# Linear attention in a macaron block: where tile t-1's summed rows are transposed within the slot of tile t

## The chip, the cores and the metric

One core of one Trainium2 chip runs the whole block in one launch. The metric is the device time of that launch in microseconds; the median of three runs of the kernel before is 2226.52 us (2219.89 to 2227.61).

## The reference

The block is half a feed-forward part (attention with 16 heads and a mixture of 8 experts), a linear-attention layer, and the same feed-forward part again, each behind a layer norm and added to x. The change is inside the linear-attention layer alone. There x is 8 batches of 512 tokens by 256, with 8 heads of 64 and segments of 64 tokens; per segment:

```python
sq = jax.nn.elu(q_s) + 1.0
att_mem = sq @ mem / (sq @ z)
sk = jax.nn.elu(k_s) + 1.0
mem = mem + jnp.einsum('bhlk,bhlv->bhkv', sk, v_s)
z = z + sk.sum(axis=-2, keepdims=True).transpose(0, 1, 3, 2)
att_dot = jax.nn.softmax(jnp.einsum('bhik,bhjk->bhij', q_s, k_s) * scale, axis=-1)
att = att_dot @ v_s
att = gate * att_mem + (1.0 - gate) * att
```

and at the end `out = att @ Wo`. All of it is float32.

## The kernel before

The linear-attention pass (`attention_pass`, from L1246) is written by hand for each engine; nothing schedules it. Each engine walks the same list of slots, one for each tile of 128 tokens (two segments): eight batches b of four tiles t. Four slots ahead of the first batch only prepare it, one behind the last only finishes it. Engines meet at semaphores, and each engine takes its instructions in the order in which the code is written.

A slot does three things at once. It computes tile t itself: `score` (L1646, q times k), the softmax on VectorE and ScalarE, `recall` (L1662, what the memory gives) and `turn_probabilities` (L1675, eight transposes of the softmax's rows). It finishes tile t-1: `weigh` (L1682, probabilities times v), `add_up` on VectorE (L1550 to L1552, gate and sum into `AT`), `turn_out` (L1691, four transposes of `AT` into PSUM bank `OB`), ScalarE's copy of `OB` to `attT` (L1435), `project_out` (L1697, eight matmul records, times Wo) and `put_out` on VectorE (L1558). And it makes parts of the next batch, in four places A, B, C and D of the slot (`PLACES`): "hsT" are transposes of the normed x, "qk" and "v" projections (four matmul records of 512 columns, L1719 and L1723), "sk" transposes of the features of k (L1729), "mem" the segment sums (L1737). They go through a ring of three PSUM banks, which ScalarE (`evacuate`) or VectorE (`memories`) empties.

For "qk" items the features follow: VectorE takes `low` = min(x, 0) (L1566), ScalarE its exponential (`exponentials`, L1420), VectorE adds them up (L1575). TensorE's order in a slot is: score, weigh, A, recall, B, turn_out, C, turn_probabilities, project_out, D. ScalarE's is: the softmax's exponential (L1426), exponentials of the last D, evacuate A and B, exponentials of A, copy to `attT`, exponentials of B, evacuate C, the two copies of `PBT` (L1444), exponentials of C, evacuate D. Batch 7 has no next batch, so in its slots all places but one item of A in the first are empty.

`OB` is one bank: the sum of `project_out` is written into the bank that the copy to `attT` has read, so project_out waits for that copy (`attT_ready`).

Of the kernel before, what the change touches and what calls it, by code (L numbers as in the profile page):

```python
# [1245 lines left out]
def attention_pass(nc, new_sem, tag, xr, ys, x_out, bank, ident, w, load, routing,  # L1246
# [42 lines left out]
    def count(kind, i, n):  # L1289
        return n * COUNT[kind] + i + 1  # L1290
# [5 lines left out]
    with ExitStack() as ctx:  # L1296
# [51 lines left out]
        @block.sync  # L1348
        def _(sp):
            def load_x(a):  # L1350
                sp.dma_start(X[a % XB][:, :, :], xr[a].rearrange("(t p) d -> p t d", p=P)).then_inc(x_loaded[a % XB], 16)

            load_x(0)
            load(sp, la_loaded)
            for a in range(1, XB):
                load_x(a)
            for b in range(B):
                sp.wait_ge(y_ready, (b + 1) * T)
                sp.dma_start(x_out[b].rearrange("(t p) d -> p t d", p=P), X[b % XB][:, :, :]).then_inc(y_stored, 16)
                sp.wait_ge(y_stored, (b + 1) * 16)  # L1360
                if b + XB < B:
                    load_x(b + XB)
# [25 lines left out]
        @block.scalar  # L1388
        def _(act):
            def root(a):  # L1390
                ln_root(act, ve, lg, rs, var_ready, log_ready, rs_ready, a)

            def evacuate(b, t, place):
                for item in items(b, t, place):
                    kind, i, n = item
                    if kind == "mem":
                        continue
                    act.wait_ge(filled[kind], count(*item))
                    source = RING[AT_RING[item] % 3]
                    if kind == "hsT":  # L1400
                        act.activation(hsT[:, i, :], source, ACT.Copy).then_inc(drained[kind], 1)
                    if kind == "qk":
                        act.activation(qk[n % 2][:, (PAIRS + i) % QK, :], source, ACT.Copy).then_inc(drained[kind], 1)
                    if kind == "v":

                        wait(act, l_filled, (n - 1) * T)
                        act.activation(V[n % 2][:, i, :, 0:DK], source.rearrange("p (h v) -> p h v", v=DK),
                                       ACT.Copy).then_inc(drained[kind], 1)
                    if kind == "sk":

                        if i == 0:
                            wait(act, filled["mem"], n * U)
                        act.activation(sk[:, i, :], source, ACT.Copy).then_inc(drained[kind], 1)

            def exponentials(b, t, place):
                for item in items(b, t, place):
                    kind, i, n = item
                    if kind == "qk":
                        act.wait_ge(low_ready, count(*item))
                        act.activation(low[:, i % 2, :], low[:, i % 2, :], ACT.Exp).then_inc(ex_ready, 1)  # L1420

            def slot(b, t):
                g, before = tile(b, t), tile(b, t - 1)
                if g is not None:
                    act.wait_ge(s_ready, g + 1)
                    act.activation(SS[:, g % 2, :, :], SS[:, g % 2, :, :], ACT.Exp, scale=SCALE).then_inc(e_ready, 1)  # L1426
                if (b, t) != SLOTS[0]:
                    exponentials(*((b, t - 1) if t else (b - 1, T - 1)), "D")
                evacuate(b, t, "A")
                evacuate(b, t, "B")  # L1430
                exponentials(b, t, "A")
                if before is not None:
                    act.wait_ge(attT_filled, before + 1)
                    wait(act, o_filled, before)
                    act.activation(attT[:, :, :].rearrange("p c i -> p (c i)"), OB, ACT.Copy).then_inc(attT_ready, 1)  # L1435
                exponentials(b, t, "B")
                evacuate(b, t, "C")
                if g is not None:
                    for half in range(2):
                        act.wait_ge(pbT_filled, g * 2 + half + 1)  # L1440
                        if half == 0:

                            wait(act, l_filled, g)
                        act.activation(PBT[:, half * PAIRS:(half + 1) * PAIRS, :].rearrange("p h i -> p (h i)"),  # L1444
                                       LB[half], ACT.Copy).then_inc(pbT_ready, 1)
                exponentials(b, t, "C")
                evacuate(b, t, "D")
                if t == 2 and b + 2 < B:
                    root(b + 2)

            act.preload_act_table_set(LN_TABLE)
            root(0)
            act.wait_ge(la_loaded, 80)
            act.activation(w["gate"][:, :], w["gate"][:, :], ACT.Exp, scale=-1.0).then_inc(gate_exp, 1)
            act.wait_ge(init, INIT)
            for b, t in SLOTS:
                slot(b, t)
# [175 lines left out]
        def _(pe):  # L1633
# [67 lines left out]
            def make(b, t, place):  # L1701
                for item in items(b, t, place):
                    kind, i, n = item
                    at = AT_RING[item]
                    to = RING[at % 3]
                    if at >= 3:
                        held = ORDER[at - 3]
                        pe.wait_ge(drained[held[0]], count(*held))
                    if kind == "hsT":
                        pe.wait_ge(hs_ready, n + 1)  # L1710
                        for tt in range(T):
                            last = pe.transpose(to[:, tt * P:(tt + 1) * P], HS[:, tt, i * P:(i + 1) * P], ident[:, :])
                    if kind == "qk":
                        if i == 0:
                            pe.wait_ge(drained["hsT"], (n + 1) * DC)
                        weight = w["la_k"] if i < PAIRS else w["la_q"]
                        pair = i % PAIRS
                        for c in range(DC):
                            last = pe.matmul(to, weight[:, c, pair * P:(pair + 1) * P], hsT[:, c, :],  # L1719
                                             start=(c == 0), stop=(c == DC - 1))  # L1720
                    if kind == "v":
                        for c in range(DC):
                            last = pe.matmul(to, hsT[:, c, i * P:(i + 1) * P], w["la_v"][:, c, :],  # L1723
                                             start=(c == 0), stop=(c == DC - 1))
                    if kind == "sk":
                        if i == 0:
                            pe.wait_ge(sqk_ready, n * QK + PAIRS)
                        for pair in range(PAIRS):
                            last = pe.transpose(to[:, pair * P:(pair + 1) * P],  # L1729
                                                sqk[n % 2][:, PAIRS + pair, i * P:(i + 1) * P], ident[:, :])  # L1730
                    if kind == "mem":
                        tt, rows = i // 2, slice((i % 2) * LSEG, (i % 2 + 1) * LSEG)
                        pe.wait_ge(drained["v"], count("v", tt, n))
                        pe.wait_ge(drained["sk"], count("sk", tt, n))
                        for h in range(H):
                            pair, one = h // 2, h % 2
                            last = pe.matmul(to[one * DK:(one + 1) * DK, pair * VW:(pair + 1) * VW],  # L1737
                                             sk[rows, tt, h * DK:(h + 1) * DK], V[n % 2][rows, tt, h, :], start=True, stop=True)
                    last.then_inc(filled[kind], 1)

            def slot(b, t):
                g, before = tile(b, t), tile(b, t - 1)
                if g is not None:
                    score(g)
                if before is not None:
                    weigh(before)
                make(b, t, "A")
                if g is not None:
                    recall(g)
                make(b, t, "B")  # L1750
                if before is not None:
                    turn_out(before)
                make(b, t, "C")
                if g is not None:
                    turn_probabilities(g)
                if before is not None:
                    project_out(before)
                make(b, t, "D")
# [224 lines left out]
```

## Time and profile before

| what | value |
|---|---|
| median of three runs | 2226.52 us |
| the profiled execution | 2226.73 us |
| its span | 2225.0 us |
| TensorE busy in the span | 1844.2 us (83%) |
| VectorE | 1480.0 us (67%) |
| ScalarE | 932.0 us (42%) |
| linear-attention slots that the change touches | 27, between about 906 and 1262 us |
| one batch of four slots there | 53.5 us |

The kernel is three stages in a row, and the linear attention is the middle one, from about 864 to 1325 us. Only what happens in it matters here. A batch's four slots repeat from batch to batch within a few hundredths of a microsecond, so one batch (about 1107 to 1161 us) stands for all. "Busy" of TensorE is modelled from its instructions, so an instruction that waits for its operand with others in flight can still look busy; distances between starts tell more. A timeline row gives the start, the duration over all its instructions, the engine, the line, and in brackets the idle time before it.

### The profile page before, as it was taken

The page shows a single profiled execution, that of the slowest core. Times are in us where ns is not written, and L with a number is a line of the kernel's source. Part 1 is how long each engine was busy: PE and PEld are TensorE (multiplying, and loading weights), DVE is VectorE, ACT ScalarE, POOL GpSimd, SP SyncE. Part 2 cuts the span into 40 slices and gives each one's busy share as a digit, 9 for nine tenths or more (in the row PEclk, how much of TensorE's full clock was granted, in tenths as well). Part 3 has the DMA queues.
Part 4 walks back from the last instruction along what each step waited for, and adds up shares of the span by engine and source line. Part 5 has one row for each costly group of instructions (what it writes and reads, how often), then busy time and mean ns, then how long its engine had stood idle before and what let it go on. Part 6 is the DMA issues. An engine that isn't in the chain of part 4 may idle for free. (4 is left out here: it accounts for less than half of the span.)

```text
span 2225.0 us, 40905 instructions
## 1 busy us (share of the span) xinstructions
PE 1844.2 (83%) x12392; PEld 1023.6 (46%) x12393; DVE 1480.0 (67%) x3529; ACT 932.0 (42%) x1694; POOL 553.3 (25%) x640
## 2 busy tenths in 40 slices
PE   1899999999759994999999963899999998499930
PEld 1443333332259982677766641233333332299920
DVE  2578898888244444888888653888888883354433
ACT  0146666666512222444444410266666667122200
POOL 2221233331122214211110001223333311322256
PEclk9789999999979996999999975799999999699965
DMA  8326333321022223111110015344333220122245
GB/s 197 62 50 136 70 57 70 72 57 21 11 76 71 71 70 128 32 39 39 39 39 11 11 41 107 63 91 118 66 64 69 59 31 13 59 74 71 71 141 184
DMA packets 154622, 153.21 MB, mean 69 GB/s; under 512 B 20364, under 2 KB 145036, under 8 KB 154124
## 3 DMA queue, kind: packets, MB, share of 16 engines
q1 hardware_dynamic: 113600, 98.95, 19.7%
q10 hardware_dynamic: 30636, 27.21, 4.5%
q0 software_dynamic: 10240, 25.18, 4.0%
q8 instruction: 82, 1.34, 0.2%
q14 instruction: 64, 0.52, 0.1%
HBM read 86.60 MB, written 58.20 MB: 65 GB/s over the span
## 5 line engine op out<-in xcount | busy, mean ns | idle before, releaser
L590 DVE TENSOR_REDUCE f_M<-bank 128x1 f32<-128x512 f32 x1024 | 672.6, 685 | 179.9 <-PE bank L868 170.1
L498 ACT ACTIVATE f_PT<-bank 128x512 f32<-128x512 f32 x1024 | 571.0, 595 | 282.8 <-PE bank L885 277.9
L868 PE MATMUL bank<-f_KS,f_QS 96*128 96x512 bf16 x1024 | 404.2, 401 | 59.4 <-DVE f_M L590 27.1
L885 PE MATMUL bank<-f_QS,f_KS 99*128 99x512 bf16 x1024 | 392.5, 387 | 45.1 <-ACT f_PT L498 31.4
L885 PEld LDWEIGHTS bank<-f_QS,f_KS 99*128 99x128 bf16 x1024 | 99.6, 99 | 422.5 <-ACT f_PT L498 316.8
L895 PE MATMUL bank<-f_PT,f_V 128*32 128x512 f32 x2048 | 271.3, 603 | 0.0
L868 PEld LDWEIGHTS bank<-f_KS,f_QS 96*128 96x128 bf16 x1024 | 101.5, 100 | 179.6 <-DVE f_M L590 110.6
L1129 PE MATMUL bank<-f_room,f2m_gT 128*128 x568 | 136.2, 383 | 0.2 <-issue 0.2
L1129 PE MATMUL bank<-f_room,f1m_gT 128*128 x568 | 135.9, 383 | 0.1
L427 POOL DMA_INDIRECT routed_rows<-f_AO,f_rows_i x128 | 124.5, 973 | 42.0 <-issue 42.0
L1065 ACT ACTIVATE f2m_gT<-f2m_hb 128x512 f32<-128x512 f32 x71 | 44.7, 630 | 154.9 <-DVE f2m_hb L1086 154.9
L1065 ACT ACTIVATE f1m_gT<-f1m_hb 128x512 f32<-128x512 f32 x71 | 44.7, 630 | 154.7 <-DVE f1m_hb L1086 154.7
L1129 PEld LDWEIGHTS bank<-f_room,f2m_gT 128*128 128x128 f32 x568 | 103.7, 193 | 11.8 <-issue 0.6
L1129 PEld LDWEIGHTS bank<-f_room,f1m_gT 128*128 128x128 f32 x568 | 103.7, 193 | 11.7 <-issue 0.5
L399 POOL TENSOR_TENSOR f_xr<-f_hs,f_half 128x1024 f32<-128x1024 f32 x16 | 30.3, 1892 | 249.4 <-DVE f_hs L100 233.6
L424 POOL TENSOR_TENSOR f_pool_carrier<-f_zero 128x1 f32<-128x1 f32 x16 | 3.1, 193 | 333.3 <-issue 174.6
L1053 POOL COPY f2m_w1t<-folded_w 128x512 f32 x71 | 43.5, 613 | 156.9 <-PE bank L1118 150.5
L1053 POOL COPY f1m_w1t<-folded_w 128x512 f32 x71 | 43.5, 613 | 156.6 <-PE bank L1118 150.1
L1086 DVE TENSOR_TENSOR f2m_hb<-bank,b 128x512 f32<-128x512 f32 x71 | 49.1, 692 | 44.6 <-PE bank L1118 44.6
L1086 DVE TENSOR_TENSOR f1m_hb<-bank,b 128x512 f32<-128x512 f32 x71 | 49.1, 692 | 43.8 <-PE bank L1118 43.8
L895 PEld LDWEIGHTS bank<-f_PT,f_V 128*32 128x32 f32 x2048 | 44.2, 108 | 73.3 <-ACT f_PT L498 42.0
L1118 PE MATMUL bank<-f1m_xT,f1m_w1t 128*128 128x128 f32 x568 | 76.8, 280 | 0.0
(254 smaller groups left out, 2929.7 us busy)
## 6 DMA issues: line engine op xcount, KB each, us to landing
f_QS<-q_parts SPq DMA_DIRECT2D x192, 64.0 KB
f_KS<-k_parts SPq DMA_DIRECT2D x168, 64.0 KB
expert_rows<-f1m_y ACTq DMA_DIRECT2D x71, 128.0 KB, 1.8
expert_rows<-f2m_y ACTq DMA_DIRECT2D x71, 128.0 KB, 1.7
xr<-f_xr SPq DMA_DIRECT2D x16, 512.0 KB, 3.1
f_room<-in_L_ffn_w SPq DMA_DIRECT2D x2, 4096.0 KB, 21.9
q_parts<-f_q SPq DMA_DIRECT2D x16, 384.0 KB, 2.5
k_parts<-f_k SPq DMA_DIRECT2D x16, 384.0 KB, 2.5
```

What stands on the lines that cost most here:

```text
L399: pool.tensor_tensor(XR[:, :, :], HS[:, :, :], half[:, :].unsqueeze(2).to_broadcast([P, T, D]), ALU.mult).then_inc(xr_half, 1)
L427: pool.indirect_dma_start(out=xs, out_offset=bass.IndirectOffsetOnAxis(ap=rows_i[:, t, n:n + 1], axis=0), in_=AO[par][:, t, :], in_offset= ...
L498: act.activation(PT[:, i % 8, :], SCE[i % 2][:, :], ACT.Exp).then_inc(probs_ready, 1)
L590: dve.tensor_reduce(M[:, t, h:h + 1], SCM[(a * SC + i) % 3][:, :], AX.X, ALU.max).then_inc(scm_drained, 1)
L868: pe.matmul(SCM[(a * SC + i) % 3][:, :], QS[par][0:K_MAX, h, t * P:(t + 1) * P], KS[par][0:K_MAX, h, :], start=True, stop=True).then_inc(s ...
L885: pe.matmul(SCE[i % 2][:, :], KS[par][0:K_EXP, h, t * P:(t + 1) * P], QS[par][0:K_EXP, h, :], start=True, stop=True).then_inc(sce_filled, 1)
L895: pe.matmul(PVB[hq * PV_W:(hq + 1) * PV_W, :], V[par][:, t, head(q, hq), :], PT[:, i % 8, :], start=(t == 0 and q % 2 == 0), stop=(t == T ...
L1053: pool.tensor_copy(W1[:, buf, :], w["w1"][:, ds(e * F, F)]).then_inc(w1_ready, 1)
L1065: act.activation(GT[:, buf, :, :], Hb[:, buf, :, :], ACT.Gelu).then_inc(gT_ready, 1)
L1086: dve.tensor_tensor(Hb[:, buf, :, :], HB[buf].rearrange("p (f t) -> p f t", t=P), w["b1"][:, ds(e * FC, FC)].unsqueeze(2).to_broadcast([P, ...
L1118: last = pe.matmul(HB[buf][:, f * P:(f + 1) * P], W1[:, buf, f * P:(f + 1) * P], XT[:, buf, :], start=True, stop=True)
L1129: last = pe.matmul(OB[buf][:, 0:D], GT[:, buf, f, :], w["w2"][:, ds(e * (FC * D) + f * D, D)], start=(f == 0), stop=(f == FC - 1))
```

## The change

On TensorE `turn_out` of the tile before moves from between B and C to behind C. On ScalarE the copy to `attT` moves behind the exponentials of B and the evacuation of C. VectorE's, GpSimd's and the DMA queue's orders are the same.

```diff
@@ scalar: slot(b, t)
                 exponentials(b, t, "A")
+                exponentials(b, t, "B")
+                evacuate(b, t, "C")
                 if before is not None:
                     act.wait_ge(attT_filled, before + 1)
                     wait(act, o_filled, before)
                     act.activation(attT[:, :, :].rearrange("p c i -> p (c i)"), OB, ACT.Copy).then_inc(attT_ready, 1)
-                exponentials(b, t, "B")
-                evacuate(b, t, "C")
@@ tensor: slot(b, t)
                 make(b, t, "B")
+                make(b, t, "C")
                 if before is not None:
                     turn_out(before)
-                make(b, t, "C")
```

ScalarE in a slot t = 2, before: the copy to `attT` stands between the exponential of `low` (item of place A) and the copy of C's item from its bank to `la_qk`.

```order
L1413 ACTIVATE la_sk<-bank 128x512
L1420 ACTIVATE la_low<-la_low 128x512
L1435 ACTIVATE la_attT<-bank 128x512
L1403 ACTIVATE la_qk<-bank 128x512
L1444 ACTIVATE la_PBT<-bank 128x512 x2
```

The same slot with the change (the line of the copy is now L1437):

```order
L1413 ACTIVATE la_sk<-bank 128x512
L1420 ACTIVATE la_low<-la_low 128x512
L1403 ACTIVATE la_qk<-bank 128x512
L1437 ACTIVATE la_attT<-bank 128x512
L1444 ACTIVATE la_PBT<-bank 128x512 x2
```

One copy from PSUM now stands ahead of the copy to `attT`. In a slot t = 0 it is an exponential and a copy, as the next two pieces show, before and then with the change.

```order
L1403 ACTIVATE la_qk<-bank 128x512
L1435 ACTIVATE la_attT<-bank 128x512
L1420 ACTIVATE la_low<-la_low 128x512
L1403 ACTIVATE la_qk<-bank 128x512
L1444 ACTIVATE la_PBT<-bank 128x512 x2
```

```order
L1403 ACTIVATE la_qk<-bank 128x512
L1420 ACTIVATE la_low<-la_low 128x512
L1403 ACTIVATE la_qk<-bank 128x512
L1437 ACTIVATE la_attT<-bank 128x512
L1444 ACTIVATE la_PBT<-bank 128x512 x2
```

TensorE in a slot t = 2 (L1729 is B's item, L1719 C's, L1691 `turn_out`, L1675 `turn_probabilities`, L1697 `project_out`), as a difference:

```order
 L1662 MATMUL bank<-la_MEM,la_sqk 64x65 x16
 L1729 MATMUL bank<-ident,la_sqk 128x128 x4
+L1719 MATMUL bank<-la_hsT,la_q 128x512 x2
 L1691 MATMUL bank<-ident,la_AT 128x128 x4
-L1719 MATMUL bank<-la_hsT,la_q 128x512 x2
 L1675 MATMUL bank<-ident,la_PB 128x128 x8
 L1697 MATMUL bank<-la_o,la_attT 128x256 x4
```

Between `turn_out` and `project_out` stood C's item and `turn_probabilities`; now only `turn_probabilities` does. (Such a row counts instructions of the program; a float32 matmul leaves two records in the trace, a transpose one.)

## Rows read from the trace of the kernel before

**Rows 1.** Windows: width, busy us of PE, PEld, DVE, ACT, POOL, clock, DMA
```profile
906.00:1262.00 356.00, 354.19 (x3901) 247.53 (x3900) 298.96 (x741) 157.29 (x292) 41.81 (x45) 1.00 0.10 31
1260.00:1280.00 20.00, 16.92 (x228) 14.05 (x228) 13.68 (x32) 6.79 (x12) 0.00 (x0) 0.86 0.01 2
```

**Rows 2.** Waits, 906 to 1262 us, engines PE and DVE: total, times, longest
```profile
PE bank L1719 <- DVE la_MEM L1585: 1.8, 6, 0.3
...
DVE la_mx L1511 <- PE bank L1646: 34.2, 27, 2.4
```

**Rows 3.** Timeline of TensorE, slot t = 2
```profile
1143.67 1.04 PE L1675 MATMUL bank<-ident,la_PB 128*128 128x128 f32 x8
...
1146.42 1.88 PE L1723 MATMUL bank<-la_v,la_hsT 128*128 128x512 f32 x4
```

**Rows 4.** Timeline of ScalarE, slot t = 2
```profile
1143.42 0.63 ACT L1420 ACTIVATE la_low<-la_low 128x512 f32<-128x512 f32 x1 [1.11 <-DVE la_low L1566]
1143.96 0.58 ACT L1435 ACTIVATE la_attT<-bank 128x512 f32<-128x512 f32 x1
1144.43 0.59 ACT L1403 ACTIVATE la_qk<-bank 128x512 f32<-128x512 f32 x1
```

**Rows 5.** Timeline of TensorE, slot t = 1
```profile
1127.90 1.99 PE L1723 MATMUL bank<-la_v,la_hsT 128*128 128x512 f32 x4
1129.73 0.60 PE L1691 MATMUL bank<-ident,la_AT 128*128 128x128 f32 x4
1130.16 1.88 PE L1723 MATMUL bank<-la_v,la_hsT 128*128 128x512 f32 x4
1131.88 1.04 PE L1675 MATMUL bank<-ident,la_PB 128*128 128x128 f32 x8
...
1134.48 0.60 PE L1729 MATMUL bank<-ident,la_sqk 128*128 128x128 f32 x4
```

**Rows 6.** Timeline of ScalarE, slot t = 1
```profile
1129.92 0.60 ACT L1407 ACTIVATE la_V<-bank 128x512 f32<-128x512 f32 x1 [1.94 <-PE bank L1723]
...
1131.46 0.59 ACT L1435 ACTIVATE la_attT<-bank 128x512 f32<-128x512 f32 x1
```

**Rows 7.** Timeline of TensorE, slot t = 3
```profile
1157.44 1.09 PE L1675 MATMUL bank<-ident,la_PB 128*128 128x128 f32 x8
...
1160.16 0.60 PE L1729 MATMUL bank<-ident,la_sqk 128*128 128x128 f32 x4
```

**Rows 8.** Timeline of ScalarE, slot t = 3
```profile
1157.70 0.58 ACT L1435 ACTIVATE la_attT<-bank 128x512 f32<-128x512 f32 x1
```

**Rows 9.** Timeline of TensorE, slot t = 0
```profile
1114.67 0.60 PE L1691 MATMUL bank<-ident,la_AT 128*128 128x128 f32 x4
...
1116.82 1.04 PE L1675 MATMUL bank<-ident,la_PB 128*128 128x128 f32 x8
...
1119.43 1.88 PE L1719 MATMUL bank<-la_hsT,la_k 128*128 128x512 f32 x4
```

**Rows 10.** Timeline of ScalarE, slot t = 0
```profile
1116.48 0.63 ACT L1420 ACTIVATE la_low<-la_low 128x512 f32<-128x512 f32 x1 [0.53 <-DVE la_low L1566]
1117.02 0.60 ACT L1403 ACTIVATE la_qk<-bank 128x512 f32<-128x512 f32 x1
```

**Rows 11.** Timeline of TensorE, gaps ahead of the first changed slot
```profile
899.68 0.66 PE L1712 MATMUL bank<-ident,la_hs 128*128 128x128 f32 x4 [0.52 <-DVE la_MEM L1585]
...
904.62 1.04 PE L1675 MATMUL bank<-ident,la_PB 128*128 128x128 f32 x8
```

**Rows 12.** Timeline of TensorE, batch 7 (nothing to make)
```profile
1275.55 1.97 PE L1675 MATMUL bank<-ident,la_PB 128*128 128x128 f32 x8 [1.93 <-DVE la_PB L1528]
1277.31 3.62 PE L1697 MATMUL bank<-la_o,la_attT 128*128 128x256 f32 x8
```

**Rows 13.** Timeline of the pass's last tile, TensorE and ScalarE
```profile
1321.24 0.60 ACT L1435 ACTIVATE la_attT<-bank 128x512 f32<-128x512 f32 x1 [6.46 <-PE bank L1691]
...
1321.89 3.43 PE L1697 MATMUL bank<-la_o,la_attT 128*128 128x256 f32 x8 [0.69 <-ACT la_attT L1435]
```

## The prediction, made blind

> **What bounds the kernel now.** I read the split of the span first, then windows over the linear-attention pass, then its waits, then the timelines of TensorE and ScalarE slot by slot. The page's chain of waits only covers the last stage, so it says nothing here. The change touches 27 slots: (b, t) from (0, 1) to (6, 3). Slot (0, 0) has no tile before it, and batch 7 has nothing in C, so nothing moves there. These slots lie between 906 and 1262 us, where TensorE is busy 354.19 of 356 us at a granted clock of 1.00, its 2.4 GHz level [rows 1]. The only wait of TensorE that the profile names there is for VectorE's memory sum, 1.8 us in six pieces [rows 2]. VectorE waits for TensorE's score in every one of the 27 slots, 34.2 us together [rows 2]. So TensorE sets the pace and VectorE starts each slot afresh from the score: what VectorE does in a slot, and what ScalarE does behind it, stands at a fixed distance from the score.
>
> One wait doesn't show as idle time. In slot t = 1 the distance from the first transpose of turn_probabilities to the first instruction behind project_out is 1134.48 - 1131.88 = 2.60 us [rows 5], in t = 0 it is 1119.43 - 1116.82 = 2.61 [rows 9]. The same instructions take 1146.42 - 1143.67 = 2.75 us in t = 2 [rows 3] and 1160.16 - 1157.44 = 2.72 in t = 3 [rows 7]. In these two the copy to attT is the late one: from its start to the end of project_out it is 1146.42 - 1143.96 = 2.46 us [rows 3, 4] and 1160.16 - 1157.70 = 2.46 [rows 7, 8]. I use that as a rule of this kernel: what stands behind project_out starts at the later of (turn_probabilities' start + 2.60) and (the copy's start + 2.46). So already now 0.15 and 0.12 us are lost there, and every delay of the copy to attT in t = 2 and t = 3 goes straight to TensorE.
>
> **The change part by part.** No instruction is added or removed.
>
> 1. TensorE's turn_out goes behind C. It could win something only if TensorE now waited for AT, and no such wait is in the 27 slots [rows 2]. So the gain of waiting later is zero.
>
> 2. Its place among the matmuls. A projection behind transposes takes 1131.88 - 1130.16 = 1.72 us, one in front of transposes behind matmuls 1129.73 - 1127.90 = 1.83 [rows 5]. One such border goes and one moves; a gain or a loss of up to 0.11 per slot, 3.0 us over 27. In t = 0, 2 and 3 it is covered, since the copy to attT is then last by far more (below); I take zero. If that cover is gone, it is -3.0 to +3.0.
>
> 3. ScalarE, t = 2 and t = 3 (7 slots each, 14). The order was exponential, copy to attT, evacuate C; it becomes exponential, evacuate C, copy to attT. The exponential is tied to VectorE's low (it waited 1.11 us for it) and stays at 1143.42; what stands next starts 0.54 us later [rows 4]. C's item is there in time: in t = 2 its matmuls, with turn_out behind them, end where they end now, at 1143.67, so C is done about 0.43 earlier, and the evacuation can follow about 0.19 behind that (1129.92 against 1129.73) [rows 3, 5, 6], at 1143.43. It starts at 1143.96. A copy from PSUM holds the engine 0.47 us (1144.43 - 1143.96) [rows 4]; with the 0.50 to 0.54 seen behind the others I take 0.49. The copy to attT starts at 1144.45, turn_out's transposes being done by then, and TensorE is 0.49 late. The same in t = 3, where C also has the segment sums behind the projection, so that its evacuation is ready earlier still. 14 x 0.49 = 6.9 us.
>
> 4. ScalarE, t = 0 (6 slots, b = 1 to 6). Here the copy to attT also goes behind B's exponential, which waits for VectorE's low and starts at 1116.48; evacuate C follows at 1117.02 [rows 10] (C is done at about 1114.67 + 1.72 to 1.83 = 1116.5 [rows 9, 5], so it is ready). The copy to attT starts 0.49 later, at 1117.51; plus 2.46 is 1119.97, where it was 1119.43 [rows 9]: +0.54. 6 x 0.54 = 3.2 us.
>
> 5. ScalarE, t = 1 (7 slots). B is a v item, so there is no exponential, and C is what comes last. C ends at 1131.88 - 0.43 = 1131.45 [rows 5], its evacuation starts at 1131.64, the copy to attT 0.49 later at 1132.13, and 2.46 on is 1134.59 against 1134.48 [rows 5]: +0.11 (it had begun at 1131.46 [rows 6], early by 0.56). 7 x 0.11 = 0.8 us.
>
> 6. Exponentials of B and evacuation of C come up to 0.5 us earlier. Nobody waits for them: VectorE takes them in its own order, behind work that hangs on the score. PBT's two copies start at the same time as now, since the three instructions in front of them are the same. The price is zero; a late PBT would show as TensorE's wait at weigh, which is over 3 us away.
>
> Each delay falls between two scores, and the next score, and with it VectorE and ScalarE, shifts by as much; so the delays add up: 6.9 + 3.2 + 0.8 = 10.9 us. From the profiled execution's 2226.73 us that gives 2237.6; the median shown is 0.2 lower, so 2237.5.
>
> Bounds of the one step that the trace shows only at one size, the hand-over from ScalarE to TensorE: lower, if the order of matmuls gives back its 0.11 and the evacuation takes 0.47: 10.9 - 3.0 - 0.5 = 7.4. Upper: in the pass's last tile project_out starts 0.65 us behind the copy (1321.89 - 1321.24) [rows 13], and an evacuation with its whole 0.59 in front of the copy [rows 4] adds 0.10 a slot: 10.9 + 2.7 = 13.6; with the 3.0 of part 2 on top 16.6, which I give little weight. The forecast's own range is 2233 to 2241.
>
> **The rivals.**
>
> A. The delay is paid once and no more. If VectorE's lows hung on VectorE's own backlog and not on the score, TensorE would be late by 0.5 us once, and from then on the copy to attT would be in time, because TensorE comes later against ScalarE. Place: VectorE's maximum (L1511) at the head of each slot; it decides where that instruction stops waiting. Then the sum is 0.5 to 1, less the 14 x about 0.14 = 1.9 us now lost in t = 2 and 3 and up to 3.0 us of part 2: 2222.5 to 2227.5, about 2225.5, not slower. Against it: 27 waits in 27 slots [rows 2]. For it: the profile puts a wait down only to its last releaser, and the waits are short in some slots.
>
> B. The clock. In batch 7, behind an idle time of 1.93 us, project_out's eight took 3.62 us where they take 1.83 at full clock [rows 12, 3], and the granted clock of 1260 to 1280 us is 0.86 [rows 1]. If the new gaps, one in each slot, lowered it like that, 27 slots of 13.4 us would take 1/0.86 as long: 362 x 0.163 = 59 us, 2296; if it hit one slot in five, about 2249. Against it: TensorE stood idle 0.52 us at 899.68 and ran its eight transposes at 904.62 in 1.04 us, as in the middle of the pass [rows 11, 3]; the new gaps are no longer. The Trainium skill (TensorE: Matmul & The Clock Gate, "A second HAM failure mode: psum-queue depth-cycling") tells of a kernel whose short idle times between groups of matmuls made the clock swing. By that rule this change would bring such a swing and cost tens of microseconds; by the rows above it brings none. The trace decides for this case, as far as 0.5 us gaps go.
>
> C. The change doesn't do what it says: TensorE's order is as written and no scheduler undoes it, and the orders show both moves. No chance of its own.
>
> **How the numbers follow.** The forecast's mechanism 0.80, A 0.12, B 0.04, other things 0.04. 0.5% of 2226.5 is 11.1 us; that is about what a measurement can tell from no change. The forecast's 10.9 lies on that border, so its 0.80 splits evenly, a little over half above it because most of what could be missed lengthens the wait. A is nearly all "same" with some "faster". Faster 0.05, same 0.46, slower 0.49. The predicted time is 2237.5; the range 2229 to 2243 holds most of the forecast's case with its upper bound and run-to-run scatter, and leaves out B and most of A.
>
> **What the profile with the change would show.** Granted clock 1.00 through the pass. Between the copy to attT and project_out TensorE stands 0.4 to 0.5 us, named ACT la_attT, in three slots of four, and about 0.1 in t = 1. From turn_probabilities' start to the instruction behind project_out: about 3.2 us in t = 0, 2.7 in t = 1, 3.2 in t = 2 and t = 3. From the copy's start on still 2.46. A batch takes about 1.6 us more than its 53.5, and VectorE's wait at L1511 is longer by the same. Wrong would be: distances unchanged in t = 2 (then parts 3 and 4 fall, and A is right), a wait of TensorE at weigh for PBT (part 6), or a clock under 1.00.

## The result, and the profile with the change

The kernel with the change takes 2238.2 us (median of seven runs, 2233.73 to 2241.52) against 2226.52 for the kernel before (2219.89 to 2229.57); the ratio is 1.0058, 95% interval [1.0042, 1.0074]. It is slower by 11.7 us, where 2237.5 was forecast. Its profiled execution has a span of 2235.7 us, 10.7 above the one before.

The windows row of the touched stretch answers to [rows 1] (width, busy time of PE, PEld, DVE, ACT and POOL, granted clock, DMA share, GB/s):

```profile
906.00:1273.00 367.00, 359.15 (x3898) 248.09 (x3896) 299.29 (x743) 157.21 (x291) 39.17 (x45) 1.00 0.10 30
```

TensorE does the same work in a stretch 11 us longer, and is now idle for 7.9 us of it instead of 1.8; the clock is still 1.00. The waits of TensorE in that stretch, and VectorE's for the score and for project_out, answer to [rows 2] (total, times, longest):

```profile
PE bank L1697 <- ACT la_attT L1437: 6.1, 19, 0.4
PE bank L1719 <- DVE la_MEM L1585: 1.8, 6, 0.3
...
DVE la_mx L1511 <- PE bank L1646: 40.0, 27, 2.4
DVE la_x L1558 <- PE bank L1697: 15.0, 14, 2.4
```

A new wait stands at the top: project_out for the copy to attT, 19 of the 20 slots in which the forecast put it at about half a microsecond (the twentieth starts its wait behind the window's end). The profile calls 6.1 us of the 11 idle. The rest shows only in distances between starts. The slot t = 2 of the kernel before, to set against the rows below, had

```profile
1144.59 1.99 PE L1697 MATMUL bank<-la_o,la_attT 128*128 128x256 f32 x8
```

so project_out started 1144.59 - 1143.67 = 0.92 us behind turn_probabilities; with the change it is 1151.15 - 1149.72 = 1.43. Of these 0.51 us more only 0.39 are called idle, because the profile lets turn_probabilities last 1.04 us from its start.

VectorE's wait for the score has grown by 5.8 us, and its wait for project_out ahead of put_out (L1558) by 4.8, from 10.2 us. Together that is the 11 us: VectorE is not the one that is late.

The slot t = 2 of the same batch as in [rows 3] and [rows 4], TensorE first, then ScalarE:

```profile
1149.29 0.60 PE L1691 MATMUL bank<-ident,la_AT 128*128 128x128 f32 x4
1149.72 1.04 PE L1675 MATMUL bank<-ident,la_PB 128*128 128x128 f32 x8
1151.15 1.99 PE L1697 MATMUL bank<-la_o,la_attT 128*128 128x256 f32 x8 [0.39 <-ACT la_attT L1437]
1152.98 0.59 PE L1723 MATMUL bank<-la_v,la_hsT 128*128 128x512 f32 x1
```

```profile
1149.49 0.63 ACT L1420 ACTIVATE la_low<-la_low 128x512 f32<-128x512 f32 x1 [1.12 <-DVE la_low L1566]
1150.03 0.58 ACT L1403 ACTIVATE la_qk<-bank 128x512 f32<-128x512 f32 x1
1150.51 0.59 ACT L1437 ACTIVATE la_attT<-bank 128x512 f32<-128x512 f32 x1
```

turn_out is done at about 1149.9, but ScalarE is in an exponential that could not start earlier, and then evacuates C. The copy to attT starts 0.48 behind the evacuation, and 1152.98 - 1150.51 = 2.47 us later TensorE has project_out behind it: the 2.46 of before. From turn_probabilities on it is 3.26 us, where it was 2.75.

In t = 0 ([rows 9, 10] before), TensorE and ScalarE:

```profile
1122.20 1.04 PE L1675 MATMUL bank<-ident,la_PB 128*128 128x128 f32 x8
1123.53 1.99 PE L1697 MATMUL bank<-la_o,la_attT 128*128 128x256 f32 x8 [0.29 <-ACT la_attT L1437]
1125.36 0.59 PE L1719 MATMUL bank<-la_hsT,la_k 128*128 128x512 f32 x1
```

```profile
1121.87 0.63 ACT L1420 ACTIVATE la_low<-la_low 128x512 f32<-128x512 f32 x1 [1.02 <-DVE la_low L1566]
1122.40 0.58 ACT L1403 ACTIVATE la_qk<-bank 128x512 f32<-128x512 f32 x1
1122.88 0.59 ACT L1437 ACTIVATE la_attT<-bank 128x512 f32<-128x512 f32 x1
```

1125.36 - 1122.20 = 3.16 us, where it was 2.61. In t = 1 ([rows 5, 6]) and t = 3 ([rows 7, 8]) TensorE's rows are

```profile
1137.81 1.04 PE L1675 MATMUL bank<-ident,la_PB 128*128 128x128 f32 x8
...
1140.54 0.49 PE L1729 MATMUL bank<-ident,la_sqk 128*128 128x128 f32 x3
...
1164.06 1.04 PE L1675 MATMUL bank<-ident,la_PB 128*128 128x128 f32 x8
...
1167.20 0.60 PE L1729 MATMUL bank<-ident,la_sqk 128*128 128x128 f32 x4
```

which gives 2.73 (2.60 before) and 3.14 (2.72 before).

Because whole times scatter by several microseconds, I use a second measure below: the time of the 27 slots in the trace, from the first `weigh` (L1682; L1685 where lines shift) of slot (0, 1) to that of (7, 0). Before it is 1268.74 - 907.93 = 360.81 us, with the change 1279.08 - 907.23 = 371.85: +11.04, where the forecast's sum is 10.9.

### The profile page after: what moved, and what is told of

It is laid out like the page before. It is cut to its first block and busy times, and to the rows that moved or that the text cites. A ratio compares the mean times of both kernels' runs of the same rounds, so it can differ in the third digit from the quotient of the medians.

```text
span 2235.7 us, 40905 instructions
## 1 busy us (share of the span) xinstructions
PE 1847.2 (83%) x12392; PEld 1021.4 (46%) x12393; DVE 1480.2 (66%) x3529; ACT 932.3 (42%) x1694; POOL 550.8 (25%) x640
## 5 line engine op out<-in xcount | busy, mean ns | idle before, releaser
L1129 PEld LDWEIGHTS bank<-f_room,f1m_gT 128*128 128x128 f32 x568 | 103.3, 192 | 11.7 <-issue 0.5
L1129 PEld LDWEIGHTS bank<-f_room,f2m_gT 128*128 128x128 f32 x568 | 103.1, 192 | 11.7 <-issue 0.5
```

Source lines behind the costliest of these rows:

```text
L1129: last = pe.matmul(OB[buf][:, 0:D], GT[:, buf, f, :], w["w2"][:, ds(e * (FC * D) + f * D, D)], start=(f == 0), stop=(f == FC - 1))
```

## The experiments

The first row repeats the result above. The six experiments are timed in five rounds against the kernel before on the same chip: the first four ran together (kernel before: 2224.28 us), the last two together (2225.60). The last column is the forecast for the 27 slots.

| kernel | median us | ratio to before, interval | 27 slots, us | against 360.81 | forecast |
|---|---|---|---|---|---|
| whole change | 2238.2 | 1.0058 [1.0042, 1.0074] | 371.85 | +11.04 | +10.9 |
| TensorE's half | 2230.21 | 1.0019 [1.0002, 1.0036] | 362.27 | +1.46 | +1.7 |
| ScalarE's half | 2241.04 | 1.0090 [1.0067, 1.0114] | 374.98 | +14.17 | +14.0 |
| whole, copy twice | 2254.93 | 1.0141 [1.0116, 1.0165] | 388.83 | +28.02 | +27.6 |
| whole, low ahead of PB | 2230.29 | 1.0027 [1.0012, 1.0042] | 365.00 | +4.19 | +4.2 |
| before, copy first | 2225.62 | 0.9995 [0.9981, 1.0009] | 359.34 | -1.47 | -1.9 |
| whole, copy before evacuation | 2227.23 | 1.0005 [0.9991, 1.0019] | 362.29 | +1.48 | +1.7 |

**TensorE's half alone.** From the kernel before:

```diff
                 make(b, t, "B")
+                make(b, t, "C")
                 if before is not None:
                     turn_out(before)
-                make(b, t, "C")
```

> TensorE's half of the change alone: turn_out behind C, ScalarE's order as in the kernel before. Theory (ScalarE's queue position is what costs): in t = 2 and t = 3 the copy to attT starts where it did, since behind C turn_out is done just when the exponential is; distance from turn_probabilities to what stands behind project_out stays 2.7 us; in t = 0 and t = 1 the copy waits for turn_out and the distance is 2.73 instead of 2.60, so 13 x 0.13 = 1.7 us: 2228.2. Rival (the place of the four transposes among the matmuls is what costs): nearly all of the 11.7 us, 2238.

+1.46 us in the slots; the rival's 11 is out. In t = 2 ScalarE's copy follows the exponential directly:

```profile
1144.58 1.04 PE L1675 MATMUL bank<-ident,la_PB 128*128 128x128 f32 x8
...
1147.39 0.59 PE L1723 MATMUL bank<-la_v,la_hsT 128*128 128x512 f32 x1
```

```profile
1144.39 0.63 ACT L1420 ACTIVATE la_low<-la_low 128x512 f32<-128x512 f32 x1 [1.17 <-DVE la_low L1566]
1144.93 0.58 ACT L1435 ACTIVATE la_attT<-bank 128x512 f32<-128x512 f32 x1
```

2.81 us, 0.06 above the 2.75 of before. The exponential starts 8.46 us behind the slot's score and not 8.41, so turn_probabilities stands 0.19 us behind it and not 0.25. Which instruction makes VectorE's `low` that much later was not tested; in the last two batches it is not later, and the distance is 2.75 to 2.76 as before. In t = 0, 1 and 3 it is 2.68 to 2.69. In t = 0 the copy waits for turn_out itself, TensorE and then ScalarE:

```profile
1117.14 0.60 PE L1691 MATMUL bank<-ident,la_AT 128*128 128x128 f32 x4
1117.58 1.04 PE L1675 MATMUL bank<-ident,la_PB 128*128 128x128 f32 x8
```

```profile
1117.78 0.60 ACT L1435 ACTIVATE la_attT<-bank 128x512 f32<-128x512 f32 x1 [1.56 <-PE bank L1691]
```

The sum agrees with its forecast partly by luck. Forecast were 13 x 0.13 = 1.7 us in t = 0 and 1 and nothing in t = 2 and 3. Measured from weigh to weigh, the 13 slots of t = 0 and 1 take 0.08 us more each, about 1.0 in all, and t = 2 and 3 take 0.04 and 0.02 more on average, which makes up about 0.4. So the place of turn_out costs 0.05 us a slot on average.

**ScalarE's half alone.** From the kernel before:

```diff
                 exponentials(b, t, "A")
+                exponentials(b, t, "B")
+                evacuate(b, t, "C")
                 if before is not None:
                     ...
-                exponentials(b, t, "B")
-                evacuate(b, t, "C")
```

> ScalarE's half alone: the copy to attT behind B's exponential and C's evacuation, TensorE's order as in the kernel before. Theory: t = 2 and 3 lose 0.49 us each (14 x 0.49 = 6.9), t = 0 loses 0.54 (6 x 0.54 = 3.2), and t = 1 loses more than with both halves, since C ends 0.43 us later there: 7 x 0.55 = 3.9. Sum 14.0: 2240.5, slower than the whole change. Rival (TensorE's order costs): no change, 2226.5. Rival (paid once): 2227.

+14.17, and slower than the whole change as forecast. The extra lies in t = 1, where TensorE's own C is 0.43 us later and the copy waits behind its evacuation:

```profile
1138.98 1.04 PE L1675 MATMUL bank<-ident,la_PB 128*128 128x128 f32 x8
1140.32 1.99 PE L1697 MATMUL bank<-la_o,la_attT 128*128 128x256 f32 x8 [0.30 <-ACT la_attT L1437]
1142.15 0.38 PE L1729 MATMUL bank<-ident,la_sqk 128*128 128x128 f32 x2
```

```profile
1137.52 1.14 ACT L1420 ACTIVATE la_low<-la_low 128x512 f32<-128x512 f32 x2
1139.18 0.60 ACT L1407 ACTIVATE la_V<-bank 128x512 f32<-128x512 f32 x1 [0.52 <-PE bank L1723]
1139.68 0.59 ACT L1437 ACTIVATE la_attT<-bank 128x512 f32<-128x512 f32 x1
```

3.17 us instead of 2.60, +0.57 where 0.55 was forecast. ScalarE even stood idle for 0.52 us ahead of that evacuation, with turn_out (begun at 1136.83, 0.60 us long) over for more than a microsecond: an engine that takes its work in order waits for C and can't turn to the copy. TensorE's half therefore softens ScalarE's; the two are not a sum (1.46 + 14.17 against 11.04). By the whole time this kernel is 14.9 to 25.4 us slower than the kernel before (the ratio's interval times 2224.28), a little more than the slots account for; where the rest would lie no trace shows.

**The delay doubled.** From the whole change:

```diff
                     wait(act, o_filled, before)
+                    act.activation(attT[...], OB, ACT.Copy).then_inc(att_first, 1)
+                    act.wait_ge(att_first, before + 1)
                     act.activation(attT[...], OB, ACT.Copy).then_inc(attT_ready, 1)
```

> The whole change, with the copy to attT made twice in a row (the second waits for the first), so that the suspected delay is longer by one copy in each of the 27 slots. It also happens in the five slots of batch 7 and behind it, where the same is exposed. Theory: each wait grows by 0.62 us, 27 x 0.62 = 16.7 and up to 5 x 0.62 = 3 more: 2238.2 + 17 to 20 = 2255 to 2258, granted clock still 1.00 between 906 and the pass's last full slot. Rival (paid once): about 2239. Rival (gaps of 1 us lower the clock): above 2270 with a granted clock below 1.00 in the pass.

Against the whole change the 27 slots take 16.98 us more, where 16.7 was forecast: the delay is paid in every slot, in full (0.63 us each, weigh to weigh). The up to 3 us more that the forecast of 2255 to 2258 us allowed for batch 7 did not show: from the weigh of slot (7, 0) to the last one it takes 47.09 us, where the whole change takes 46.70. The slot t = 2, TensorE and then the touched stretch's window and wait:

```profile
1162.88 1.04 PE L1678 MATMUL bank<-ident,la_PB 128*128 128x128 f32 x8
1164.92 1.99 PE L1700 MATMUL bank<-la_o,la_attT 128*128 128x256 f32 x8 [1.00 <-ACT la_attT L1440]
1166.75 0.59 PE L1726 MATMUL bank<-la_v,la_hsT 128*128 128x512 f32 x1
```

```profile
906.00:1296.00 390.00, 365.82 (x3942) 252.44 (x3941) 305.47 (x755) 177.50 (x327) 39.37 (x45) 1.00 0.09 28
```

```profile
PE bank L1700 <- ACT la_attT L1440: 22.4, 27, 1.0
```

TensorE now stands idle in each of the 27 slots, 1.00 us in t = 2, 0.9 in t = 3 and t = 0 and 0.5 in t = 1, and the clock is still 1.00. That ends both the rival in which the delay is paid once and the one of the clock, for gaps of this size.

**VectorE's low ahead of PB.** If the copy is late because the exponential in front of it hangs on VectorE's low, an earlier low must free it. From the whole change (`spread` is the product into PB, cut out of `probabilities`):

```diff
                 if g is not None:
                     probabilities(g)
                 if last is not None:
                     features(*last, "D")
                 lows(b, t, "A")
+                if g is not None:
+                    spread(g)
```

> The whole change, with VectorE's low of place A (and the features in front of it) moved ahead of the product that writes PB, so that A's exponential runs about 1.4 us earlier in t = 2 and 3 and is out of the way of C's evacuation. Theory (the chain score, VectorE, low, exponential, evacuation, copy, project_out): the wait in t = 2 and 3 shrinks to what turn_out's own end allows, 2.73 us from turn_probabilities on; t = 0 has no exponential of A and keeps its 3.25, t = 1 its 2.73. Sum against the kernel before 6 x 0.54 + 7 x 0.13 = 4.2: 2230.7. Rival (the copy is late because ScalarE's evacuation waits for TensorE, not because of the exponential): no change against the whole change, 2238.

+4.19 where 4.2 was forecast; t = 0 keeps its 3.15 us (the expectation's 3.25 is a slip, 2.61 + 0.54 is 3.15). In t = 2 the exponential starts at 1144.19, ahead of C's evacuation by more than it lasts, and ScalarE then waits for TensorE:

```profile
1144.19 0.62 ACT L1420 ACTIVATE la_low<-la_low 128x512 f32<-128x512 f32 x1
1145.41 0.60 ACT L1403 ACTIVATE la_qk<-bank 128x512 f32<-128x512 f32 x1 [0.60 <-PE bank L1722]
1145.91 0.59 ACT L1437 ACTIVATE la_attT<-bank 128x512 f32<-128x512 f32 x1
```

```profile
1145.65 1.04 PE L1678 MATMUL bank<-ident,la_PB 128*128 128x128 f32 x8
...
1148.38 0.59 PE L1726 MATMUL bank<-la_v,la_hsT 128*128 128x512 f32 x1
```

2.73 us. This shows the chain from VectorE's low on: low, exponential, evacuation, copy, project_out. Its first link, that low stands at a fixed distance from the score, shows in the slots t = 2, whose scores start at 1135.01 before and at 1141.07 with the change: the exponential starts 1143.42 - 1135.01 = 8.41 us behind the one and 1149.49 - 1141.07 = 8.42 behind the other.

**The copy first.** From the kernel before, to see whether the 0.15 and 0.12 us already lost there were the copy's:

```diff
-                exponentials(b, t, "A")
                 if before is not None:
                     ...
+                exponentials(b, t, "A")
                 exponentials(b, t, "B")
```

> The kernel before, with ScalarE's copy to attT in front of A's exponentials and not behind them; TensorE as in the kernel before. Theory: the 0.15 us in t = 2 and 0.12 in t = 3 that were lost before the change go, so that from turn_probabilities to what stands behind project_out it is 2.60 in all four slots: 7 x 0.15 + 7 x 0.12 = 1.9 us less, 2224.6, and the 27 slots together 358.9 us where they were 360.8. A's exponentials in t = 1 come 0.5 us later, which VectorE's wait for the next score covers. Rival (2.75 is what these instructions take in t = 2 and 3, whatever the copy does): no change.

The slots take 1.47 us less, not 1.9, and the whole time can't tell it from the kernel before (0.9995, interval over 1). In t = 2 it is 2.60 as forecast. In t = 3 the copy starts at 1146.64, over 2 us ahead of turn_probabilities, and yet:

```profile
1148.81 1.09 PE L1675 MATMUL bank<-ident,la_PB 128*128 128x128 f32 x8
1149.74 1.89 PE L1697 MATMUL bank<-la_o,la_attT 128*128 128x256 f32 x8
1151.47 0.60 PE L1729 MATMUL bank<-ident,la_sqk 128*128 128x128 f32 x4
```

2.66 us: 0.06 of the 0.12 was not the copy's. There turn_probabilities stands behind the small matmuls of "mem", as in t = 3 only, and the distance to project_out is 0.93 and not 0.87 as in t = 2; that these matmuls are the reason is inferred from their place.

**The copy before C's evacuation.** From the whole change:

```diff
                 exponentials(b, t, "B")
-                evacuate(b, t, "C")
                 if before is not None:
                     ...
+                evacuate(b, t, "C")
```

> The whole change but for one thing: the copy to attT stays in front of C's evacuation (behind B's exponential). Theory: C's evacuation alone is what costs, in all slots; t = 2 and 3 get back to 2.73 at most, and t = 0 too, since B's exponential has begun before turn_out is done there; t = 1 stays at 2.7. Sum against the kernel before 13 x 0.13 = 1.7 us: 2228.2, 27 slots in 362.5 us, as with TensorE's half alone. Rival (in t = 0 the exponential is what costs): t = 0 keeps 3.15 instead of 2.73, 6 x 0.42 = 2.5 us more, 365.0 us.

362.29 us, +1.48: the loss is gone but for what TensorE's half costs alone. In t = 0, where the copy still stands behind B's exponential:

```profile
1119.52 1.04 PE L1675 MATMUL bank<-ident,la_PB 128*128 128x128 f32 x8
...
1122.20 0.59 PE L1719 MATMUL bank<-la_hsT,la_k 128*128 128x512 f32 x1
```

2.68 us, not 3.15. So B's exponential ahead of the copy costs nothing as long as the evacuation is not there too. That does not clear it of the 0.55 us of the whole change: there the evacuation starts right behind the exponential, at 1122.40, while turn_out, which stands behind C's matmuls, had begun at 1121.77. In t = 1, with no exponential in the way, the evacuation starts 1137.57 - 1137.37 = 0.20 us behind turn_out's start. By that distance (an estimate) the evacuation alone would have started at 1121.97 in t = 0, and the slot would have lost about 0.13 us, as t = 1 does, and not 0.55. The kernel with the evacuation and without the exponential ahead of the copy was not run for t = 0; in t = 2 the kernel with the early low is that case, and it gave 2.73.

## Why the prediction was right

Right in direction, size and mechanism, with two of the signs that it named off in size (below). By its own steps:

1. No gain from turning AT later: right. TensorE had no wait for AT to lose.

2. The place among the matmuls, taken at zero inside bounds of 3.0: with everything else as before it costs 1.46 us, about 1.0 of it in t = 0 and 1, where the distance from turn_probabilities is 2.68 instead of 2.60 (in t = 0 the copy waits for turn_out), and in the whole change it is covered, as the slots t = 2 and 3 below show.

3. t = 2 and t = 3 at 0.49 each: measured by the distance from turn_probabilities 0.51 and 0.42, by the length of the whole slot (weigh to weigh, means of seven) 14.16 - 13.67 = 0.49 and 12.95 - 12.46 = 0.49. In t = 3 the first measure is the smaller one because turn_probabilities itself comes 0.06 later there, in the shadow of the late copy.

4. t = 0 at 0.54: the slot went from 13.57 to 14.12 us, 0.55. The forecast said the copy goes behind an exponential and an evacuation; the last experiment shows that without the evacuation only 0.08 of it is left, as in TensorE's half alone, and by the estimate there, without the exponential about 0.13 would be.

5. t = 1 at 0.11: 13.91 - 13.78 = 0.13.

6. PBT and weigh: right, no such wait came up.

The rule that carried it, copy's start + 2.46 us, held in every kernel that ran with 2.46 to 2.49 wherever the copy was the late one. The other half of the rule, 2.60 as the floor in all slots, was off by 0.06 in t = 3; that was not needed for the sum. A batch takes 55.14 us, 1.66 more than before, where 1.6 was forecast.

Two signs came smaller. The idle time of TensorE ahead of project_out is 0.27 to 0.39 us in three slots of four and none in t = 1, where 0.4 to 0.5 and 0.1 were forecast: the rest of the delay shows only in distances between starts. And VectorE's wait for the score did not grow by all that the batches do, but by 5.8 of 11 us; the other 4.8 stand at its wait for project_out, which the prediction did not consider. The 1.83 us that rival B gives for project_out at full clock is in none of the rows that it names; the trace with the change has it, 1152.98 - 1151.15. The prediction put the outcome on the border of 0.5%, and the measurement, 0.58% with an interval from 0.42% to 0.74%, can't say on which side of it the true value lies.

Rival A (paid once) failed on the 27 slots of the change itself, on the doubled copy, and on VectorE's wait for the score, which grew from 34.2 to 40.0 us. Rival B (the clock) failed on a granted clock of 1.00 with gaps of up to 1.00 us. The failure mode that the Trainium skill tells of (TensorE: Matmul & The Clock Gate, "A second HAM failure mode: psum-queue depth-cycling"), short idle times between groups of matmuls that make the clock swing, did not occur here: one gap of 0.3 to 0.4 us in three slots of four left the clock at 1.00, and so did one of 0.5 to 1.0 us in every slot.

## What to carry to other kernels

An engine that looks fully busy can already be waiting: compare the distance between the same two instructions in slots that differ only in what stands before them, and find the start that predicts it. When a producer is moved to just in front of its consumer, look at the third engine that hands over between them, and at what stands ahead of the hand-over in its queue; here 0.48 us of another copy in ScalarE's queue cost 0.5 us of TensorE in each of 20 slots, while TensorE's own reordering, by itself, cost 1.5 us in all. How late the hand-over then is depends on the instruction ahead of that copy as well: where the exponential in front of it was early (t = 2, with low ahead of PB), the same copy cost nothing against the kernel before: 13.65 us from weigh to weigh, and 13.67. A copy that the pacing engine waits for goes ahead of copies that nobody waits for; with that order the same TensorE reordering can't be told from the kernel before (1.0005 [0.9991, 1.0019]).

## What the runs showed of the hardware

The changed stage repeats well from run to run, and what stands ahead of it does not. The 27 slots take 362.27 and 362.29 us in the two kernels for which the same was forecast (TensorE's half, and the copy before the evacuation). The linear attention's first transposes, up to which all eight profiled kernels are the same, start between 856.18 and 865.66 us; seven of the eight start at 862.8 or later. The earliest and the latest are (the kernel with the copy first, then the one with the copy before the evacuation)

```profile
856.18 1.94 PE L1712 MATMUL bank<-ident,la_hs 128*128 128x128 f32 x8 [29.81 <-DVE la_hs L100]
```

```profile
865.66 1.94 PE L1712 MATMUL bank<-ident,la_hs 128*128 128x128 f32 x8 [29.84 <-DVE la_hs L100]
```

They are 9.5 us apart, nearly the size of the effect. Windows over the first 855 us give the reason that the records offer:

```profile
0.00:855.00 855.00, 705.31 (x3945) 366.91 (x3946) 546.65 (x1293) 374.54 (x679) 224.90 (x274) 0.94 0.33 78
```

```profile
0.00:855.00 855.00, 714.88 (x3945) 369.72 (x3946) 540.35 (x1267) 373.77 (x676) 222.76 (x270) 0.93 0.33 77
```

As many matmuls, but 9.6 us more of busy time at a mean granted clock of 0.93 and not 0.94. Between 50 and 100 us the granted clock is 0.78 in the first and 0.68 in the second, between 100 and 150 us 0.93 and 0.80. That the clock is the cause was not tested. Batch 7 and the tile behind it scatter too, with two gaps in each slot (1.15 to 1.93 us before, the longest in [rows 12]) and the granted clock below 1.00 (0.86 in [rows 1], and 0.72 to 0.84 in the kernel before over the slots from 1269 us on): from the weigh of slot (7, 0) to the last one it took 47.68 us before, 46.70 with the change and 45.65 with ScalarE's half, in code that is the same.
